# Attention outputs made transposed, with fp32 values stationary in four column groups and fp32 exponentials moving

**Profiler page.** One profiled execution on the slowest core, in us unless ns is written; L12 is line 12 of the kernel. 1 busy time (PEld: TensorE's weight loads), 2 busy tenths in 40 slices (PEclk: granted clock), 3 DMA queues, 4 the chain that ended last, 5 costly groups with the idle time before them and its releaser, 6 DMA issues.

```text
span 616.0 us, 14632 instructions
## 1 busy us (share of the span) xinstructions
PE 505.7 (82%) x5322; PEld 330.7 (54%) x5322; DVE 411.0 (67%) x923; ACT 335.9 (55%) x640; POOL 276.7 (45%) x306
## 2 busy tenths in 40 slices
PE   5974299628888888888789177999999999999868
PEld 5863045415555454545578134566666666666446
DVE  3679845437887878786477885666666666666245
ACT  4456545306776868686615004665566566566243
POOL 9301000254645554535204218788887666663100
PEclk8887589956999999999888559999999999999999
DMA  8800015793755786412101206555556655654294
GB/s 234 217 1 0 2 42 211 167 295 96 144 134 120 152 163 128 117 51 71 53 0 66 88 5 227 181 189 189 216 184 201 220 191 183 218 187 167 70 291 118
DMA packets 49201, 86.04 MB, mean 140 GB/s; under 512 B 6672, under 2 KB 35440, under 8 KB 49136
## 3 DMA queue, kind: packets, MB, share of 16 engines
q0 software_dynamic: 14288, 52.31, 26.5%
q1 hardware_dynamic: 34272, 32.42, 21.1%
q10 hardware_dynamic: 576, 0.40, 0.3%
HBM read 67.59 MB, written 17.38 MB: 138 GB/s over the span
## 4 chain that ended last, share of the span: by engine, by line
PE 48%; ACT 16%; DVE 15%; DMA 9%; issue 6%; SPq 4%; POOL 3%; POOLq 0%; DVEq 0%; ACTq 0%
PE ps L1609 16%; PE ps L1629 9%; ACT arena L772 4%; DMA qk_scratch<-weights 3%; ACT xn L767 3%; PE ps L1619 3%; PE ps L1539 2%; PE ps L1354 2%; PE ps L1673 2%; DMA arena<-mT 2%; DVE shared_c L933 2%; ACT weights L758 2%; SPq L450 1%; PE ps L1601 1%; ACT wf L767 1%
## 5 line engine op out<-in xcount | busy, mean ns | idle before, releaser
L1609 PE MATMUL ps<-weights,shared_c 128*128 x516 | 125.3, 379 | 0.8 <-ACT shared_c L820 0.8
L825 ACT COPY arena<-ps 128x1024 f16<-128x1024 f16 x43 | 43.5, 1012 | 51.4 <-PE ps L1619 51.4
L1609 PEld LDWEIGHTS ps<-weights,shared_c 128*128 128x128 f16 x516 | 47.0, 98 | 41.7 <-issue 1.1
L1629 PE MATMUL ps<-weights,arena 128*128 x516 | 64.5, 274 | 2.4 <-ACT arena L825 2.4
L615 POOL DMA_INDIRECT y_scratch<-shared_c,dst_i x43 | 45.0, 1047 | 39.0 <-DVE shared_c L1222 33.2
L588 POOL DMA_INDIRECT shared_c<-x_scratch,src_i x43 | 44.5, 1034 | 37.0 <-DVE tab L1205 24.5
L1629 PEld LDWEIGHTS ps<-weights,arena 128*128 128x128 f16 x516 | 46.3, 97 | 25.4 <-issue 19.0
L1460 PE MATMUL ps<-identb,onesb 128*128 128x512 bf16 x182 | 56.7, 405 | 0.8 <-issue 0.8
L767 ACT ACTIVATE xn<-ps,shift 128x512 f32<-128x512 f32 x32 | 22.4, 700 | 58.1 <-PE ps L1370 57.9
L820 ACT COPY shared_c<-ps 128x512 f16<-128x512 f16 x43 | 25.2, 586 | 50.7 <-PE ps L1601 50.7
L1033 DVE TENSOR_REDUCE mx<-ps 128x8 f32<-128x1024 f32 x32 | 39.1, 1221 | 17.4 <-PE ps L1370 17.4
(11 more groups left out here) (235 smaller groups left out, 1199.6 us busy)
## 6 DMA issues: line engine op xcount, KB each, us to landing
stage<-in_L_ffn_W POOLq DMA_DIRECT2D x24, 256.0 KB, 3.1
weights<-in_L_ffn_W POOLq DMA_DIRECT2D x24, 256.0 KB, 3.9
qk_scratch<-weights SPq DMA_DIRECT2D x8, 564.0 KB
arena<-qk_scratch SPq DMA_DIRECT2D x32, 141.0 KB, 5.0
weights<-in_patches SPq DMA_DIRECT2D x8, 384.0 KB, 11.2
v_scratch<-weights SPq DMA_DIRECT2D x17, 136.0 KB, 4.4
x_scratch<-shared_c SPq DMA_DIRECT2D x3, 768.0 KB, 3.7
arena<-qk_scratch SPq DMA_DIRECT2D x32, 70.5 KB, 5.5
```

The costliest lines, as they stand in the source:

```text
L825: nc.scalar.copy(sT[:, t.z, :, :, :].rearrange("p s m n -> p (s m n)"), bank(2).bitcast(fp16)).then_inc(a_sT, 1)
L1609: last = mm(o, xt[:, z, x, k, :], wres[:, s, bass.ds(e, 1), c:c + HID].rearrange("p e n -> p (e n)"), start=(k + x + s == 0), stop=(k == K ...
L1629: last = mm(o, sT[:, t.z, x, m, :], wres[:, s, bass.ds(e, 1), c:c + D].rearrange("p e n -> p (e n)"), start=(m + x + s == 0), stop=(m == M ...
```

**Timings so far.**

| what | value |
|---|---|
| median of 3 runs | 622.18 us (621.66 to 624.79) |
| the profiled execution's own time | 617.74 us |
| its span in the profile | 616.0 us |
| mean granted TensorE clock | 0.911 of full speed |
| PE busy | 505.7 us (82%) |
| PE weight loads busy | 330.7 us (54%) |
| DVE busy | 411.0 us (67%) |
| ACT busy | 335.9 us (55%) |
| POOL busy | 276.7 us (45%) |

**Reference program.**

```python
B, T, G, H = (16, 141, 256, 16); HD = G // H        # as the sizes are here
q = split_heads(x @ wq + bq)                        # 16 heads of 16
k = split_heads(x @ wk + bk)
v = split_heads(x @ wv + bv)
att = jnp.einsum('bhqd,bhkd->bhqk', q, k) * (1.0 / np.sqrt(HD))
att = jnp.where(causal[None, None], att, -jnp.inf)
att = jax.nn.softmax(att, axis=-1)
y = jnp.einsum('bhqk,bhkd->bhqd', att, v)
return y.transpose(0, 2, 1, 3).reshape(b, t, g) @ wp + bp
...
h = h + attention(layernorm(h))
h = h + experts(layernorm(h))                       # top 2 of 8, hidden size 512
```

**Modification.** Lines that are only taken out are cut where the kernel above shows them. The values stay in fp32, in 32 columns for each head: its 16 values and 16 zeros, the values in the low half for even heads and in the high half for odd ones. They are now the stationary operand, and the fp32 exponentials move. Four heads at a time use four groups of 32 columns of the array, each writing its own 32 partitions, and even and odd heads accumulate into the same place. The outputs come out transposed. A second product, with ones in place of the values (`dsel`), gives the denominators in the same layout. The splits of exponentials and values, the transposes of the result (`attended`) and their copies (`keep_attended`) are gone. `normalise` writes to the projection's operand. The exponentials have one buffer and the values two, the value scratch in DRAM is 2,048 bytes a row in place of 1,088, the scores run two batch entries ahead in place of one, and most `keep_warm` products inside the loop are gone, while 30 and some more stand ahead of it.

```diff
-    v_dram = nc.dram_tensor("v_scratch", (B, T, 2 * H * (HD + 1)), fp16, kind="Internal").ap()
+    v_dram = nc.dram_tensor("v_scratch", (B, T, H * 2 * HD), fp32, kind="Internal").ap()
...
-        vt = weights[:, 12288 - NT * H * (HD + 1):12288].bitcast(fp16).rearrange("p (m s h d) -> p m s h d", m=NT, s=2, h=H)
+        VW = H * 2 * HD
+        vt = weights[:, 12288 - NT * VW:12288].rearrange("p (m h d) -> p m h d", m=NT, h=H)
+        vt_pairs = weights[:, 12288 - NT * VW:12288].rearrange("p (m h w) -> p m h w", m=NT, h=H // 2)
...
-        pw = arena[:, SQ + SK:SQ + SK + H * P].bitcast(fp16).rearrange("p (s h q) -> p s h q", s=2, h=H)
+        pe_all = arena[:, SQ + SK:SQ + SK + H * T].rearrange("p (h q) -> p h q", h=H)
...
-        VW = 2 * H * (HD + 1)
-        Vm_flat = sb("Vm", [P, NS * VW], fp16)
-        Vm = Vm_flat[:, :].rearrange("p (z s h d) -> p z s h d", z=NS, s=2, h=H)
-        Vl = sb("Vl", [P, NS, 2, H, HD + 1], fp16)
+        NV = 2
+        Vm_flat = sb("Vm", [P, NV * VW])
+        Vm = Vm_flat[:, :].rearrange("p (z h d) -> p z h d", z=NV, h=H)
+        Vl = sb("Vl", [P, NV, H, 2 * HD])
...
-        at = attended[:, 0:D].rearrange("p (h d) -> p h d", h=H)
-        atl = attended[:, D:2 * D].rearrange("p (k n) -> p k n", k=KD)
+        rd = attended[:, 0:2 * T].rearrange("p (r q) -> p r q", r=2)
...
+        def accumulated(r, j):
+
+            return ps[32 * j:32 * j + 32, 512 * (6 + r):512 * (7 + r)]
...
+            sp.wait_ge(d_vz, 1)
             for m in range(NT):
-                sp.wait_ge(d_v, m + 1)
-                sp.dma_start(v_rows[P * m:P * m + flat_rows(m), :], vt[0:flat_rows(m), m, :, :, :].rearrange("p s h d -> p (s h d)")
-                             ).then_inc(s_vout, 16)
+                sp.wait_ge(a_v, m + 1)
+                sp.dma_start(v_rows[P * m:P * m + flat_rows(m), :], vt[0:flat_rows(m), m, :, :].rearrange("p h d -> p (h d)")
+                             ).then_inc(s_vout[m // 6], 16)
             load_mrow(0)
             load_side(2, 1)
-            sp.wait_ge(s_vout, 16 * NT)
+            for g in range(3):
+                sp.wait_ge(s_vout[g], 16 * 6)
             load_values(0)
             load_values(1)
-            load_values(2)
+            sp.dma_start(wf[:, :, :], A["L0_ffn_Wf"].rearrange("(k p) n -> p k n", p=P)).then_inc(s_wf, 16)
...
+            for q in range(2):
+                nc.gpsimd.memset(dsel[:, q, HD * q:HD * (q + 1)], 1.0)
...
-            pool.wait_ge(p_emb, NI)
-            nc.gpsimd.memset(vt[:, :, 0, :, HD:HD + 1], 1.0)
-            nc.gpsimd.memset(vt[:, :, 1, :, HD:HD + 1], 0.0).then_inc(c_br, 1)
...
-            def values_hi(n):
+            def take_v(n):
                 act.wait_ge(p_v, n + 1)
                 m = flat_rows(n)
-                nc.scalar.copy(vt[0:m, n, 0, :, 0:HD], bank(6 + n % 2, D)[0:m, :].rearrange("p (h d) -> p h d", h=H)).then_inc(a_vh, 1)
+                for q in range(2):
+                    last = nc.scalar.copy(vt_pairs[0:m, n, :, 3 * HD * q:3 * HD * q + HD],
+                                          bank(6 + n % 2, D)[0:m, :].rearrange("p (h w) -> p h w", w=2 * HD)[:, :, HD * q:HD * (q + 1)])
+                last.then_inc(a_v, 1)
...
-            def keep_attended(b):
-                act.wait_ge(p_aT, b + 1)
-                o = bank(5, KD * T).rearrange("p (k t) -> p k t", k=KD)
-                nc.scalar.copy(tile_order(aT, b, 0), o[:, :, 0:IMG].rearrange("p k (hh w) -> p k hh w", w=G))
-                nc.scalar.copy(tile_order(aT, b, 1), o[:, :, IMG:T - LAST].rearrange("p k (j t) -> p k j t", t=8))
-                nc.scalar.copy(tile_order(aT, b, 2), o[:, :, T - LAST:T]).then_inc(a_aT, 1)
...
+            def exponentials(b, q):
+                act.wait_ge(p_St, 3 * b + (1, 3)[q])
+                if b:
+                    act.wait_ge(p_pv if q else p_pv0, b)
+                for r in range(2):
+                    nc.scalar.activation(pe_all[:, HALF * r + q:HALF * (r + 1):2, 0:P], bank(2 + r).rearrange("p (j k) -> p j k", j=HQ),
+                                         ACT.Exp, bias=shift[:, 0:1], scale=SCALE).then_inc(a_ex, 1)
+
+            def last_exponentials(b):
+                act.wait_ge(p_St, 3 * b + 2)
+                if b:
+                    act.wait_ge(p_pv, b)
+                nc.scalar.activation(pe_all[:, :, P:T].rearrange("p (r h) q -> p r h q", r=2),
+                                     rest_scores(0, HALF * TL).rearrange("p r (h q) -> p r h q", h=HALF),
+                                     ACT.Exp, bias=shift[:, 0:1], scale=SCALE)
+                nc.scalar.activation(pk[0:TL, :, :].rearrange("p (r h) q -> p r (h q)", r=2), rest_scores(HALF * TL, HALF * TL, TL),
+                                     ACT.Exp, bias=shift[0:TL, 0:1], scale=SCALE).then_inc(a_ex, 1)
+
             for b in range(B):
-
...
+                exponentials(b, 0)
+                weight_hi(3 * b)
+                last_exponentials(b)
+                exponentials(b, 1)
+                weight_hi(3 * b + 1)
                 weight_hi(3 * b + 2)
...
+                if u < NT // 2:
+                    zeroed = V.memset(vt_pairs[:, 2 * u:2 * u + 2, :, HD:3 * HD], 0.0)
+                    if u == NT // 2 - 1:
+                        zeroed.then_inc(d_vz, 1)
...
+            def keep_maxrows(b):
                 dve.wait_ge(p_mT, b + 1)
                 if b >= 2:
                     dve.wait_ge(s_mrow[b % 2], 32 * (b // 2))
-                V.tensor_copy(mT[:, b % 2, :], bank(3)[0:2 * H, 0:T]).then_inc(d_mT, 1)
+                V.tensor_copy(mT[:, b % 2, :], bank(4)[0:2 * H, 0:T]).then_inc(d_mT, 1)
 
             def normalise(b):
                 dve.wait_ge(p_pv, b + 1)
-                main = bank(6, H * (HD + 1)).rearrange("p (h d) -> p h d", h=H)
...
+                both = ps[:, 3072:4096].rearrange("p (r c) -> p r c", r=2)
+                link(V.reciprocal(rd, both[:, :, T:2 * T]))
+
+                def weigh(out, lo, hi, inner):
+                    return V.tensor_tensor(out, both[:, :, lo:hi].rearrange("p r (a c) -> p r a c", c=inner),
+                                           rd[:, :, lo:hi].rearrange("p r (a c) -> p r a c", c=inner), ALU.mult)
+
+                weigh(tile_order(aT, b, 0), 0, IMG, G)
+                weigh(tile_order(aT, b, 1), IMG, T - LAST, 8)
+                V.tensor_tensor(tile_order(aT, b, 2), both[:, :, T - LAST:T], rd[:, :, T - LAST:T], ALU.mult).then_inc(d_at, 1)
 
             dve.wait_ge(c_const, 1)
...
-            link(V.reduce_sum(qsel2[:, :], qtmp[:, :, :].rearrange("p h q -> p q h"), AX.X))
             for part in range(3):
                 maxima(0, part)
+            keep_maxrows(0)
+            for part in range(3):
+                maxima(1, part)
             for b in range(B):
+                if b + 2 < B:
+                    maxima(b + 2, 0)
                 if b + 1 < B:
-                    maxima(b + 1, 0)
+                    keep_maxrows(b + 1)
                 if b:
                     normalise(b - 1)
-                if b + 1 < B:
...
+                if b + 2 < B:
+                    maxima(b + 2, 1)
+                    maxima(b + 2, 2)
             normalise(B - 1)
...
                 if part == 0:
                     pe.wait_ge(s_mrow[b % 2], 32 * (b // 2 + 1))
-                    pe.wait_ge(d_mT, b + 1)
-                if b and part == 1:
-                    pe.wait_ge(a_ex, 5 * b)
-                    keep_warm(4, 1)
                 if b or part == 1:
-                    pe.wait_ge(a_ex, 5 * b + (-1, 2, 0)[part])
-                if b and part == 2:
-                    keep_warm(4, 1)
+                    pe.wait_ge(a_ex, 5 * b + (0, 2, -2)[part])
+                if part == 2:
+                    pe.wait_ge(d_mT, min(b + 2, B))
                 rows = SROWS + 2
                 if part < 2:
                     for j in range(HQ):
                         for r in range(2):
-                            hd = HALF * r + HQ * part + j
+                            hd = HALF * r + 2 * j + part
...
             def maxrows(b):
                 pe.wait_ge(d_mc, b + 1)
-                if b:
-                    pe.wait_ge(a_ex, 5 * b - 1)
-                o = bank(3)[0:2 * H, 0:T]
+                if b >= 2:
...
-            def weigh_main(b):
...
+            def weigh(b, q):
+
+                z = b % NV
+                if q == 0:
+                    if b:
+                        pe.wait_ge(d_at, b)
+                    pe.wait_ge(s_v[z], 32 * (b // NV + 1))
+                pe.wait_ge(a_ex, 5 * b + (3, 5)[q])
+
+                def product(r, c, n, values, weights):
+                    for j in range(HQ):
+                        hd = HALF * r + 2 * j + q
+                        last = mm(accumulated(r, j)[:, c:c + n], values(hd), weights[:, hd, 0:n],
+                                  start=(q == 0 and c == 0), stop=(q == 1 and c == T + P), tile_position=(0, 32 * j))
+                    return last
+
```

(153 more changed lines are left out.)

64 lines of the change are left out of this document (13 added, 51 removed).

**Outcome.** Run time went down by 2.9%.

The changed kernel takes 604.32 us (median of 4 runs, 603.38 to 604.48), the kernel before 621.92 us (median of 4 runs, 619.79 to 624.79). The ratio is 0.9711, with a 95% interval of 0.967 to 0.9752, so the change makes the kernel faster by about 18 us, half of the 35 us that were forecast. The profiled execution has a span of 601.6 us after 616.0 us.

What follows compares the result with a forecast made beforehand. The prediction took a chain through ACT, DVE and PE to bound the loop, then the chain of the maxima at 7.3 us an entry; 16 x 2.6 us, 42 us, off, less 7 us given back, makes 587 us, range 562 to 612.

Steps and rivals of the forecast that it cites:

- The chain that the change cuts: Attention loop, 9.97 us an entry: each exponential rounded by ACT, subtracted by DVE before PE; five subtractions, about 3.3 us, go.
- Fp32 products in column groups: PE's weighing of values: four groups side by side take 2.2 us an entry, 3 us with weight loads, against 8.8 in series.
- The forecast's own price for the series, 1.78 ns: PE's fp32 cost per column in series, from 5.46 us for 12 x 256; 4,928 columns would take 8.8 us.
- The rival forecast of 660 us: Fp32 column groups run one after another, PE needs 12.5 us an entry, kernel about 660 us; chance of slower 0.08.
- DVE's normalising: DVE's normalising of the outputs in each batch entry: about as long as before, 1.3 us in the new chain.
- The floor behind: POOL just under the new pace: three splits of 1.20 us, each with about 1 us to start a load, 6.6 us.
- The pace of 7.3 us: New loop's chain of the maxima in DVE's order: reductions, three rounds of scores and normalising, about 7.3 us a batch entry.
- The give-back of 7 us: Outside the loop's steady pace: 7 us lost to doubled value scratch before the first shifted scores, and pipeline filling and draining.

**Why the prediction had the direction right and the gain twice too large.**

The forecast was 587 us within 562 to 612 us, and 604.32 us was measured: faster as forecast, with 18 us of the 35 us that were expected. An entry (one batch entry of the attention loop) takes 9.50 us on average, after 10.05 us, where 7.3 was forecast.

**The chain that the change cuts: right, and it is the main cause of the gain.** The forecast was that ACT's rounding and DVE's subtraction of each exponential set the pace of before. With nothing but these passes cut to 64 of their columns, the kernel before took 605.69 us, 0.9677 of its 626.01 us on the same chip (0.9606 to 0.9749), and the whole change gave 0.9711. So taking the two passes off the path is enough for a gain of this size. The shares differ: short passes alone bring an entry to 9.15 us and the last two entries from 19.9 to 16.7 us; the change brings 9.50 and 12.9 us.

**Fp32 products in column groups: right.** They were expected side by side, 3 us for each batch entry with their weight loads, against 8.8 us in series. The trace of after shows four products of 141 fp32 columns (eight records) following the four before them after 0.24 us at the full clock, 0.43 ns a column, and each half of the weighing in 1.4 us, 2.8 us an entry. In series a column costs four times that: in the trace of before, six products of 256 fp32 columns, one behind the other, take 2.54 us at a granted clock of 1.00, 1.7 ns a column:

```profile
21.72 2.54 PE L1310 MATMUL ps<-weights,arena 128*128 128x256 f32 x11
```

The forecast's own price for the series, 1.78 ns, came about by two slips that cancel: it took the twelve records of 256 columns that fill 5.46 us for twelve products, and they are six, and the clock granted in that stretch was 0.50. The rival forecast of 660 us rested on the products running in series. The Trainium skill says in TensorEngine Tiling (Array Packing), section Key Properties, that tiles work independently and can load weights and multiply in parallel; here the trace agrees.

**DVE's normalising: the step that failed.** It was put at 1.3 us, about as long as before. It takes 2.5 us (205.22 to 207.76), and 1.92 us of this are the reciprocal of the denominators, one instruction of 282 columns, where a multiplication by a constant of the same shape takes 0.45 us. It stands on the path between the second half of the weighing and the next maxima. With such a multiplication in its place the kernel took 596.24 us, 8 us less. The change repeats each denominator on 16 partitions and puts 282 of them in a row, where before there were 16. The rows of before would have warned of it. The timeline of before has:

```profile
209.09 0.25 DVE L1061 RECIPROCAL rd<-ps 128x16 f32<-128x16 f32 x1
...
209.26 0.11 DVE L1062 RECIPROCAL rdl<-ps 104x2 f32<-104x2 f32 x1
```

which is 0.14 us for 14 more columns, 10 ns a column, and so 2.8 us for 282 at that slope (an estimate from these two rows); measured are 6.8 ns a column, 1.92 us. The Trainium skill, in VectorE: DVE Perf Modes, section First, the fixed hardware budget, says that the reciprocal is an iterative divide with a repeat count of 8. At the 0.96 GHz of the same page that makes an estimate of 2.35 us for 282 columns; the trace has 1.92 us, somewhat less, and it is the trace that counts.

**The clock: not in the forecast.** PE's wait for the maxima is 2.1 us in most entries, and behind it the granted clock falls to 1.2 GHz in the midst of the weighing: 0.82 on average over an entry, which then takes 9.7 us in place of 8.7. In two entries the clock held behind a wait of the same length, and why it did is not shown. With eight products that nobody reads in that wait the kernel took 597.74 us, about 9 us less by the ratios to before, at a clock of 1.00 from 160 to 200 us. The old loop had eight such products in each entry and held 1.00; the change took them out of the loop, and the forecast said nothing of what they held up. With the reciprocal out, PE waits 0.7 us at most for the maxima, and entries without a stop read 0.99 to 1.00; so the wait behind which the clock falls is mostly the reciprocal's doing.

**The floor behind: the one that was met first was not named.** POOL was taken for the next floor, at 6.6 us. With POOL's subtraction left out the kernel took 602.67 us, no clear difference. It is the DMA traffic of the expert weights that comes next. With the reciprocal left out the time fell only to 596.24 us; transfers of the maxima came late and PE stopped for up to 3.6 us within a row of products; with the reciprocal left out and the loads of the expert weights cut to an eighth of their bytes it fell to 575.11 us, while the light loads alone gave 602.56 us. That the stops shrink with the traffic (the longest from 3.6 to 1.1 us) is shown; by what way the traffic stops PE's instruction stream is not. Without both, POOL's splits of the expert weights follow each other every 2.05 us (starts at 177.43, 179.48, 181.54 us), which makes 6.2 us for three, so a floor of POOL does lie close below its shortest entries of 6.7 us.

**The pace of 7.3 us: the number came out for another kernel, by another path.** The forecast counted two reductions of 1.22 us, one of 0.74, three rounds of scores of 0.7 and the normalising of 1.3 us, and wrote about 7.3; these terms add up to 6.6. The chain that ended last in an entry at the full clock (start, duration, engine, output, line) shows one large reduction, the negation of the maxima that POOL holds back, and a half of the weighing that was in no term:

```profile
196.54 1.93 DVE attended L1035
198.50 0.51 DVE shared_c L1038 x2
...
199.08 1.14 DVE mx L1009
200.27 0.31 PE ps L1363 x15
...
200.73 0.76 DVE mxl L1013
...
201.72 1.66 DVE mall L1022
...
203.88 1.32 PE ps L1429 x56
```

Without the reciprocal's cost and without the traffic an entry takes 7.28 us on average: 6.7 us in the shortest three, and up to 8.2 us with stops and waits for transfers. That this mean meets 7.3 is in part luck. The changed kernel takes 9.50 us; 0.63 us of this goes with the reciprocal alone, and the rest of the 2.22 us only when both are gone. How clock, reciprocal and POOL's hold on DVE would share it in other combinations was not tried. DVE was forecast at 5.5 us an entry (its 8.27 us of before less 3.3 us of subtractions would be 5.0) and is busy 7.8 us.

**The give-back of 7 us did not come.** The forecast took 7 us off the gain of the loop, for the doubled value scratch and for filling and draining the pipeline. The first shifted product starts at 138.83 us, against 138.48 before, so the scratch cost 0.4 us. And the last two batch entries, priced like the others, brought 7.0 us, about as much as the thirteen before them (7.2): with no maxima left to take, the changed loop needs 7.6 and 5.3 us for an entry, where the old one needed 10 each. Its roundings are a part of that: with them cut to 64 columns it needs 8.7 and 8.0 us. One error hid part of the other: the loop gained less than forecast, its ends more.

**What to carry to other kernels.**

Price an operation by a row of the same operation: a reciprocal, a reduction and a multiplication of the same shape are three prices, and a change of layout that repeats a value makes the operation on it longer. When work leaves a chain, ask how long the engine that fed on it will now wait, and whether the filler products that are taken out with it held up the clock. Add up the terms of a pace once more, and read the granted clock of a row before a price is taken from it. And when one cost is taken away and the time hardly moves, as here with the reciprocal, take it away together with the next suspect before calling it harmless: 8 us alone, 30 us with the traffic, which alone was worth 2 to 6 us.

**What the runs showed of the hardware.**

- A reciprocal of 128 x 282 fp32 from PSUM takes 1.92 us on DVE, 4.3 times a multiplication by a constant of the same shape (0.45 us).
- Four fp32 products with 32 stationary columns and 141 moving ones, in four column groups side by side, stand in the trace as eight records and take 0.45 us; such fours follow each other every 0.24 us, 0.43 ns a column, where products that use all columns take 1.7 ns (2.54 us for six of 256), both at a granted clock of 1.00.
- A DVE operation on 32 numbers a partition took 1.5 to 1.7 us in 10 of the 16 batch entries where it had taken 0.18 us, and 0.33 us where POOL did a memset in place of its subtraction. The Trainium skill, in SBUF — State Buffer, Summary: rules for kernel authors, says that when DVE runs in a 2-port mode, or reads two SBUF inputs while GpSimd reads SBUF, the second of the two is fully blocked until the first is done; the end of the negation at 203.37 us, 0.05 us behind the 203.32 of POOL's subtraction, agrees. No run here shows in which mode the negation runs, and it had started at 201.72, ahead of the subtraction (202.15) and within POOL's issue of a load (201.56 to 202.13), so the order of the two is not the plain one of that sentence.
- PE can stop for up to 3.6 us within a row of products with no wait that the trace shows: 2.4 us at most in the changed kernel, 3.6 us without the reciprocal, and 1.1 us without the reciprocal and with the loads cut to an eighth.
- The granted clock can fall from 1.00 to 0.50 behind a wait of PE of 2.1 us, and it can hold behind a wait as long: it fell in most entries of the changed kernel and held in two.
